# Score units taken two at a time, and five of thirteen summary tiles computed between them

**Trace summary.** One profiled execution on the slowest core, in us unless ns is written; L12 is line 12 of the kernel. 1 busy time (PEld: TensorE's weight loads), 2 busy tenths in 40 slices (PEclk: granted clock), 3 DMA queues, 4 the chain that ended last, 5 costly groups with the idle time before them and its releaser, 6 DMA issues. The chain is left out here.

```text
span 1483.8 us, 25737 instructions
## 1 busy us (share of the span) xinstructions
PE 1351.4 (91%) x9838; PEld 961.4 (65%) x9838; DVE 1051.1 (71%) x1921; ACT 833.3 (56%) x1176; POOL 385.2 (26%) x461
## 2 busy tenths in 40 slices
PE   3999999999999999999999799999899999767774
PEld 3747648548457467476484488888688888645552
DVE  4487596686785876976866667556556666569985
ACT  3494693783963945937838733433233333248875
POOL 1030232121211301321220124112122121237765
PEclk9999999999999999999999899999999999898875
DMA  7844916808628448269089383353523525100000
GB/s 213 280 184 140 329 56 209 328 5 282 252 62 305 171 119 316 104 198 330 10 260 308 102 212 91 86 139 96 127 75 79 144 74 133 58 1 8 15 8 28
DMA packets 118490, 220.26 MB, mean 148 GB/s; under 512 B 44168, under 2 KB 86352, under 8 KB 116336
## 3 DMA queue, kind: packets, MB, share of 16 engines
q1 hardware_dynamic: 117456, 216.21, 46.7%
q0 software_dynamic: 928, 2.62, 0.6%
HBM read 150.35 MB, written 68.45 MB: 147 GB/s over the span
## 5 line engine op out<-in xcount | busy, mean ns | idle before, releaser
L827 ACT ACTIVATE probs<-ps 128x1024 f32<-128x1024 f32 (+1 forms) x416 | 413.9, 1027 | 33.0 <-PE ps L695 33.0
L942 DVE TENSOR_SCALAR probs<-probs,prob_max 128x1024 f32<-128x1024 f32 (+1 forms) x416 | 335.8, 821 | 71.4 <-ACT probs L827 65.7
L712 PE MATMUL ps<-probs,vaug 128*32 128x256 f32 (+1 forms) x3328 | 264.2, 391 | 8.9 <-DVE probs L942 8.3
L695 PEld LDWEIGHTS ps<-qstk,kstk 64*128 64x128 f32 (+1 forms) x1664 | 120.1, 180 | 166.4 <-ACT probs L827 116.3
L695 PE MATMUL ps<-qstk,kstk 64*128 64x256 f32 (+1 forms) x1664 | 205.5, 327 | 3.8 <-ACT probs L827 2.8
L1224 ACT CAST h_hi<-hw 128x512 fp32r<-128x512 f32 x96 | 59.5, 620 | 205.1 <-DVE hw L1312 205.1
L1308 DVE TENSOR_TENSOR hu<-sg,wb 128x512 f32<-128x512 f32 x96 | 91.9, 958 | 85.3 <-ACT sg L1222 84.9
L1122 PE MATMUL ps<-xnT,whi_g 128*128 128x512 f32 x384 | 123.8, 404 | 13.7 <-POOL wlo_d L1356 7.4
L784 ACT ACTIVATE ek<-ps 128x256 f32<-128x256 f32 (+1 forms) x104 | 39.7, 382 | 159.1 <-PE ps L615 159.1
L1122 PE MATMUL ps<-xnT,whi_u 128*128 128x512 f32 x384 | 122.3, 400 | 6.0 <-DVE hw L1312 6.0
L1314 DVE TENSOR_TENSOR h_lo<-hw,h_hi 128x512 fp32r<-128x512 f32 x96 | 67.5, 703 | 65.9 <-ACT h_hi L1224 65.9
(11 more groups left out here) (234 smaller groups left out, 2658.5 us busy)
## 6 DMA issues: line engine op xcount, KB each, us to landing
kstk<-kparts SPq DMA_DIRECT2D x16, 3202.0 KB, 11.9
kparts<-kpart SPq DMA_DIRECT2D x64, 400.5 KB, 5.6
kparts<-kpart SPq DMA_DIRECT2D x64, 400.0 KB, 5.9
wb<-wT_rows SPq DMA_DIRECT2D x34, 384.0 KB, 5.4
ctxT_raw<-ctxT SPq DMA_DIRECT2D x16, 800.5 KB, 7.4
ctx<-ctx SPq DMA_DIRECT2D x8, 1536.0 KB
wb<-wT_rows SPq DMA_DIRECT2D x34, 256.0 KB, 5.1
qstk<-qparts SPq DMA_DIRECT2D x16, 512.0 KB, 4.6
```

The source lines that it names most:

```text
L695: mm = pe.matmul(ps[0:n, c:c + S], kstk[rows, h // 2, t * P:t * P + n], qstk[rows, h // 2, :], start=True, stop=True)
L712: mm = pe.matmul(ps[32 * j:32 * j + 32, c:c + S], vaug[0:n, t, h * VW:h * VW + 32], probs[0:n, u % PROBS, COL[j]:COL[j] + S], start=(t == ...
L827: act.activation(probs[0:n, u % PROBS, :], ps[0:n, c:c + 2 * BANK], ACT.Exp).then_inc(exp_done, 1)
L942: dve.tensor_scalar(probs[0:n, u % PROBS, :], probs[0:n, u % PROBS, :], PROB_MIN, w["prob_max"][0:n, c:c + 1], ALU.max, ALU.min).then_inc( ...
```

**Old kernel.**

| | before |
|---|---|
| time, median of 3 runs | 1482.06 us (1481.11 to 1482.65) |
| profiled execution: time, span | 1485.79 us, 1483.8 us |
| TensorE busy | 1351.4 us (91%) |
| VectorE busy | 1051.1 us (71%) |
| ScalarE busy | 833.3 us (56%) |
| GpSimd busy | 385.2 us (26%) |
| granted TensorE clock, 130 to 780 us | 1.00 |

**Computes.**

```python
# first cross attention, per batch element: x (256 x 256), ctx (1601 x 256), 16 heads of 16
scores = jnp.clip(jnp.einsum('bhsd,bhtd->bhst', q, k) / scale, -50.0, 50.0)
probs = jax.nn.softmax(jnp.where(attend, scores, -50.0), axis=-1)
ctx0 = jnp.einsum('bhst,bhtd->bhsd', probs, v)
# a feed-forward of 32 experts with 8 chosen, then the linear attention over the same context
k = feature_map(ctx @ Wk.T)                       # where(x > 0, x + 1, exp(x))
kv_summary = jnp.einsum('bhsd,bhse->bhde', k, v)  # v = ctx @ Wv.T
k_sum = k.sum(axis=-2)
# then attention by kv_summary and k_sum, and a ternary-weight feed-forward
```

**Patch.** TensorE issues the scores of two units, then the weighted products of two earlier units, then one summary piece. Tiles 0 to 5 of the summary stay in the front, 6 and 7 stand between the first scores, and 8 to 12 are cut into four pieces each: one half of phi's columns, one half of the context's columns, as four matmuls of 32 output rows. Their phi tiles are kept in the buffers of the tokens (`x_in`, `xnT`) and the third ring buffer until then. The context's last five tiles, and the next tokens, are loaded later; the product of summary and Wv moves from units 1 to 16 to units 42 to 51. The two early key chunks of the next element are issued together. The split keys are written to device memory once instead of twice and read back with a broadcast. The experts' loops are unrolled in the program, TensorE's wait for the cleared accumulators stands behind the first up step of the second half, and some buffers and waits at the passage to the experts move.

```diff
@@ -85,6 +85,9 @@
 SPLIT_AT, SPLIT_EVERY = 9, 2
 KWRITE = [(0, 800), (800, T - 800)]
 LAG = 3
+WHOLE = 8
+FRONT = 6
+CPIECE = [(0, P), (P, D + 1 - P)]
 PROBS = 4
 
 
@@ -107,9 +110,14 @@
 
 
 def load_context(sp, a, w, b):
-    sp.dma_start(w["ctx"][:, 0:NT - 1, 0:D],
-                 a["ctx_2048"][b, 0:(NT - 1) * P, :].rearrange("(n p) d -> p n d", p=P)).then_inc(w["ctx_in"], 16)
-    sp.dma_start(w["ctx"][0:TROWS[-1], NT - 1, 0:D], a["ctx_2048"][b, (NT - 1) * P:T, :]).then_inc(w["ctx_in"], 16)
+    sp.dma_start(w["ctx"][:, 0:WHOLE, 0:D],
+                 a["ctx_2048"][b, 0:WHOLE * P, :].rearrange("(n p) d -> p n d", p=P)).then_inc(w["ctx_in"], 16)
+
+
+def load_context_rest(sp, a, w, b):
+    sp.dma_start(w["ctx"][:, WHOLE:NT - 1, 0:D],
+                 a["ctx_2048"][b, WHOLE * P:(NT - 1) * P, :].rearrange("(n p) d -> p n d", p=P)).then_inc(w["ctx_rest"], 16)
+    sp.dma_start(w["ctx"][0:TROWS[-1], NT - 1, 0:D], a["ctx_2048"][b, (NT - 1) * P:T, :]).then_inc(w["ctx_rest"], 16)
 
 
 def load_turned(sp, a, w, b):
@@ -396,6 +404,7 @@
                 sp.dma_start(w["wq0"][:, :, :], halves(a["wq0T"])).then_inc(mats_in, 16)
                 sp.dma_start(mask_raw[:, :], a["maskT"]).then_inc(mats_in, 16)
                 load_context(sp, a, w, 0)
+                load_context_rest(sp, a, w, 0)
                 sp.dma_start(w["rw"][:, :, :], a["rwT"].rearrange("(k p) e -> p k e", p=P)).then_inc(w["rw_in"], 16)
                 sp.dma_start(w["wv1"][:, :, :], halves(a["wv1T"])).then_inc(mats_in, 16)
                 sp.dma_start(w["wo0"][:, :, :], a["wo0T"]).then_inc(mats_in, 16)
@@ -466,6 +475,11 @@
     PLACE = {u: n for n, u in enumerate(ITEMS)}
     PER = [len(range(s, len(ITEMS), 4)) for s in range(4)]
     OUT_BANK = 5
+
+    def phi_of(t):
+        if t < WHOLE:
+            return phi[:, t % 3, :]
+        return (x_in[:, 0, :], x_in[:, 1, :], xnT[:, 0, :], xnT[:, 1, :], phi[:, 2, :])[t - WHOLE]
 
     def use(b, what):
         n = PLACE[what]
@@ -539,15 +553,15 @@
                         sp.wait_ge(klo_done, b * 4 + half * 2 + q + 1)
                         for i in range(PARTS):
                             for r in range(2):
-                                sp.dma_start(kparts_dram[half, r, :, i, :, c:c + n].rearrange("e x t -> x e t"),
-                                             kpart[i][r * WIDE:(r + 1) * WIDE, c:c + n].bitcast(F32).unsqueeze(1)
-                                             .to_broadcast([WIDE, PARTS, n])).then_inc(kpart_out, 16)
+                                sp.dma_start(kparts_dram[half, r, i, :, c:c + n],
+                                             kpart[i][r * WIDE:(r + 1) * WIDE, c:c + n].bitcast(F32)).then_inc(kpart_out, 16)
 
                 def stack_keys(b, half):
                     sp.wait_ge(kpart_out, b * 256 + 128 * half + 128)
-                    sp.dma_start(kstk[:, half * HPAIRS:(half + 1) * HPAIRS, 0:T].bitcast(F32),
-                                 kparts_dram[half].rearrange("r e i (d m) t -> (r e i d) m t", m=HPAIRS)
-                                 ).then_inc(kstk_in[half], 16)
+                    for r in range(2):
+                        sp.dma_start(kstk[r * SROWS:(r + 1) * SROWS, half * HPAIRS:(half + 1) * HPAIRS, 0:T].bitcast(F32),
+                                     kparts_dram[half, r].rearrange("i (d m) t -> (i d) m t", m=HPAIRS).unsqueeze(0)
+                                     .to_broadcast([PARTS, PARTS * HD, HPAIRS, T])).then_inc(kstk_in[half], 16)
 
                 def stack_queries(b):
                     sp.wait_ge(qlo_done, b + 1)
@@ -589,13 +603,17 @@
                         load_turned(sp, a, w, b + 1)
                     stack_keys(b, 1)
                     if b + 1 < B:
-                        sp.wait_ge(kc_done, (b + 1) * NT)
+                        sp.wait_ge(kc_done, b * NT + WHOLE)
                         load_context(sp, a, w, b + 1)
-                        load_tokens(b + 1)
                     if b >= 1:
                         sp.wait_ge(x1_out, 16 * b)
                         sp.dma_start(x_res[:, :, :], a["x"][b].rearrange("(n p) d -> p n d", p=P)).then_inc(x_res_in, 16)
-                sp.wait_ge(kc_done, B * NT)
+                    if b + 1 < B:
+                        sp.wait_ge(kc_done, b * NT + WHOLE + 2)
+                        load_tokens(b + 1)
+                        sp.wait_ge(kc_done, (b + 1) * NT)
+                        load_context_rest(sp, a, w, b + 1)
+                sp.wait_ge(val_ready, B * NT)
                 sp.wait_ge(key_ready, B * 8)
                 expert_weights(sp, a, w["raw"], 0, w["raw_in"])
                 sp.wait_ge(w["r_out"], 32 * (B - 2))
@@ -603,6 +621,7 @@
                     for i in range(PARTS):
                         sp.dma_start(w["xnT"][i][0][:, :, e * S:(e + 1) * S].bitcast(F32), xr_dram[i, e]).then_inc(w["xr_in"], 16)
                 sp.wait_ge(w["wT_out"], 16 * (B - 2))
+                sp.wait_ge(kc_done, B * NT)
                 routing_rows(sp, w["wb0"], wT_dram, 0, w["wb_in"][0])
 
             @block.tensor
@@ -647,14 +666,28 @@
                 def summary(b, t):
                     pe.wait_ge(phi_ready, b * NT + t + 1)
                     if t == 0:
-                        pe.wait_ge(ctx_in, 32 * b + 32)
+                        pe.wait_ge(ctx_in, 16 * b + 16)
                         if b > 0:
                             pe.wait_ge(kv_stored, b)
                     n = TROWS[t]
                     for i in range(KT):
-                        mm = pe.matmul(bank(6 + i, D + 1), phi[0:n, t % 3, i * P:(i + 1) * P], ctx[0:n, t, :],
-                                       start=(t == 0), stop=(t == NT - 1))
+                        mm = pe.matmul(bank(6 + i, D + 1), phi_of(t)[0:n, i * P:(i + 1) * P], ctx[0:n, t, :],
+                                       start=(t == 0), stop=False, skip_group_check=True)
                     mm.then_inc(kc_done, 1)
+
+                def summary_piece(b, k):
+                    t, i, (c, m) = WHOLE + k // 4, k // 2 % 2, CPIECE[k % 2]
+                    if k == 0:
+                        pe.wait_ge(w["ctx_rest"], 32 * b + 32)
+                    if k % 4 == 0:
+                        pe.wait_ge(phi_ready, b * NT + t + 1)
+                    n = TROWS[t]
+                    for j in range(4):
+                        mm = pe.matmul(ps[32 * j:32 * j + 32, (6 + i) * BANK + c:(6 + i) * BANK + c + m],
+                                       phi_of(t)[0:n, i * P + 32 * j:i * P + 32 * j + 32], ctx[0:n, t, c:c + m],
+                                       start=False, stop=(t == NT - 1), skip_group_check=True)
+                    if k % 4 == 3:
+                        mm.then_inc(kc_done, 1)
 
                 def turn_tokens(b):
                     s = wait_bank(b, ("xturn", 0))
@@ -679,9 +712,9 @@
                     half, t, g = u // UH, u % UH // 2, u % 2
                     if u == 0:
                         pe.wait_ge(qstk_in, b * 32 + 32)
-                        pe.wait_ge(kstk_in[0], b * 16 + 16)
+                        pe.wait_ge(kstk_in[0], b * 32 + 32)
                     if u == UH:
-                        pe.wait_ge(kstk_in[1], b * 16 + 16)
+                        pe.wait_ge(kstk_in[1], b * 32 + 32)
                     if u < 2:
                         for s in (2 * u, 2 * u + 1):
                             pe.wait_ge(bank_free[s], (b + 1) * PER[s])
@@ -729,7 +762,7 @@
                                 project_out(pe, w, ps, b - 1, OUT_BANK)
                         else:
                             values(b, i)
-                            if i >= 2:
+                            if 2 <= i < FRONT + 2:
                                 summary(b, i - 2)
                         if b >= 2:
                             if n == 7:
@@ -742,30 +775,34 @@
                                 pe.wait_ge(w["r_kept"], b - 1)
                                 route_select(pe, w, ps, b - 2, 4, ST)
                     scores(b, 0)
-                    summary(b, NT - 2)
+                    summary(b, FRONT)
                     scores(b, 1)
-                    summary(b, NT - 1)
-                    for u in range(2, UNITS + LAG):
+                    summary(b, FRONT + 1)
+                    for u in range(2, UNITS + LAG, 2):
                         if u < UNITS:
                             scores(b, u)
-                        if u >= LAG:
-                            weighted(b, u - LAG)
-                        if u == 4:
+                            scores(b, u + 1)
+                        for v in range(max(u - LAG, 0), min(u - LAG + 2, UNITS)):
+                            weighted(b, v)
+                        if u // 2 - 1 < 4 * (NT - WHOLE):
+                            summary_piece(b, u // 2 - 1)
+                        if u == 46:
                             pe.wait_ge(kc_copied, b + 1)
                             for kt in range(KT):
                                 for i in range(KT):
```

(47 more changed lines are left out.)

**After the run.** Run time went up by 95.4%.

| | before | after |
|---|---|---|
| time, median | 1482.36 us (1481.11 to 1483.15) | 2896.35 us (2880.26 to 2910.43) |
| ratio to before | | 1.954 (95% interval 1.943 to 1.964) |
| profiled execution: time, span | 1485.79 us, 1483.8 us | 2894.23 us, 2892.5 us |
| TensorE busy | 1351.4 us (91%) | 1377.6 us (48%) |
| ScalarE busy | 833.3 us (56%) | 836.8 us (29%) |

A forecast was written before the change was run, and what follows sets the result against it. TensorE was taken to bound the front, ScalarE's exponentials the score loop, VectorE its units 30 to 50. Terms -35 + 22 - 4 - 3 = -20 gave 1462 us; predicted 1460 us, range 1437 to 1480.

The forecast's parts named there:

- The front: Keys, values and summary ahead of the score loop, TensorE-bound: five summary tiles fewer save 4.35 us per element, 35 in all.
- The loop: Score units, two a turn: exponential waits for a later-freed slot, 2.18 us instead of 2.01; 16 pairs, 22 us lost in all.
- the key-value product that was moved late: Score loop: moving it frees about 1.5 us near the start, costs VectorE about 1 near the end; -4 us.
- VectorE's stretch: Score loop, units 30 to 50: VectorE sets the pace, 17.46 of 18 us busy, so pairing was not charged there.
- The clearing between the expert halves: Between expert halves: TensorE's 6.2 us wait for a clearing now overlaps the first matmuls, -3 us.
- the unrolled loops: Expert loops, unrolled in the program: taken as nothing in the sum.
- The strongest way to a slower kernel: Score loop: pieces and tile switches keep TensorE busy 2.5 us a pair, costing 64 us, ending at 1504; slower given 0.09.

**Why the prediction was wrong.**

A gain of 20 us to about 1460 us was forecast, and the kernel took 2896 us. The main cause is the way in which the split keys are read back from device memory into the stacked tile `kstk`. This is the step that failed: the forecast left the changed transfers out of its sum, at nothing and without a reason, and they cost 1383 us. The change writes one copy to device memory instead of two, and reads each half back with two transfers whose source begins with a repeat of size 2. The kernel before with this alone took 2864.86 us against 1482.2; the changed kernel with the transfers put back took 1500.38.

What makes these reads slow is their outermost size of 2. With two real copies, laid apart so that the dimension of 2 stays outermost and no byte is read twice, the kernel before took 2944.82 us; with the repeat of 2 written as separate transfers of 32 partitions each, over the same single copy, the changed kernel took 1535.77. While the engines waited for such a read, the 16 DMA engines were busy 0.13 of the time, the share of two of them, though no view shows the single engines, and moved 32 GB/s, against 307 GB/s in the kernel before while it read a half with one transfer of 128 partitions. A half of the keys could be used 110 us after its issue, where it had landed after 11.9 us. TensorE waited for it twice per element, 1369 us over eight elements; the queries' transfers stood behind the keys in the queue, so about half of this is put down to the queries' tile. The saving of 26 MB of writes was real (68.45 to 42.22 MB), and no run shows a gain in time from it.

The Trainium skill, "DMA: Bandwidth & Descriptors", section "Why a DMA increments its semaphore by 16 and not by 1", states that a transfer runs on the largest number of engines up to 16 that divides the slowest dimension, other than 1, of both its sides. By that rule these reads run on two engines; the trace agrees, with a DMA share of 0.13 where two of 16 make 0.125. The same page of the Trainium skill, "Rules for kernel authors", names this case: a leading zero-stride repeat of c copies confines a transfer to at most c engines. The run with two real copies, 2944.82 us, shows that it takes no zero stride.

The other steps are judged on the changed kernel with the transfers put back (1500.38 us against 1481.97 before), where a gain of 20 us was forecast and 18 were lost. The parts below are from the profiled executions, whose spans are 14.3 us apart: the score loops gave 39.5 more, the stretches between them 18.8 less, the start 1.0 more, the experts and the tail 7.4 less.

- The front, the keys, values and summary ahead of an element's score loop, from which five summary tiles were taken: forecast 4.35 us less per element, 35 in all. The price of the tiles was right: from an element's first value matmul to its first scores TensorE took 38.40 us and a wait, against 42.68. What the forecast left out took a third of it back. TensorE now waits for the queries' transfer, about 0.75 us in most elements and 12.0 over the eight, where the kernel before shows one such wait of 1.0; and more of the last units' products stood behind the last exponential, 4.26 us instead of 3.60. So the time between the last exponential of one element and the first of the next fell by 2.6 to 3.1 us for most elements, and by 18.8 over the seven such stretches.
- The loop, in which TensorE now takes two units a turn: that the exponential of the odd unit would wait for a buffer freed only behind the second scores was right. A fifth buffer took this wait away, and 26 us with it. The size was off. Two units took 2.28 us, not 2.18: 1.08 from the exponential to the scores, 0.43 to the weighted products, 0.77 to the next exponential. The exponential itself (1.01), the step from the scores to the weighted products (0.43) and one unit's weighted products (0.64) make 2.08 of this, so the hand-overs between the engines took about 0.2 us and not 0.1. The loop grew by 4.2 to 4.5 us in most elements and by 39.5 in all, where 22 was forecast, less 4 for the key-value product that was moved late. The first two elements lost more, 6.7 and 5.5 us: TensorE had waited 5.59 and 1.90 us for the queries just before, and its granted clock over these loops was 0.95 and 0.98, where it was 1.00 before the change. What moving the key-value product gave, no run separates: the first eleven exponentials took 13.07 us instead of 13.36, with the cost of the pairing in it.
- VectorE's stretch: the loop from unit 30 to 50 was counted as already at VectorE's pace, so that pairing would cost nothing there. In the kernel before only eight exponentials ran at that pace, 2.33 us for two against 2.28 after; the nine behind them stood back to back in 8.94 us. That about 16 pairs pay for the pairing came out right by luck: eleven other exponentials, at the loop's start, were slow already.
- The clearing between the expert halves: the wait fell from 6.2 to 3.1 us as forecast. The span from the first expert matmul to the end fell by 7.4, in which the unrolled loops, taken as nothing, may have a part that no run separates.
- The strongest way to a slower kernel, TensorE full with pieces at 2.5 us a turn, did not happen: a turn took 2.28 us, and 2.10 with the fifth buffer, pieces and all.

So even without the transfers the pairing cost more than the moved tiles gave, by 39.5 against 18.8 us in attention. With the fifth buffer as well, the kernel took 1474.1 us, 8 less than before.

**What to carry to other kernels.**

Price every changed transfer by its outermost dimension, and not by its bytes alone: here half the written bytes came with reads at a DMA share of 0.13, and cost 1383 us. Both ways that were measured without an outermost 2 were fast: the repeat inside the write, as the kernel before has it (a half landed in 11.9 us), and separate transfers for the copies (the median of the four landed in 14.1 us). When two steps of a pipeline are merged into one turn, look at each ring of buffers again: a ring of four that was deep enough for single units made every second exponential wait 0.25 us.

**What the runs showed of the hardware.**

- Four reads of 32 partitions over a single copy held the DMA engines busy 0.94 of a stretch and moved 219 GB/s, where one read of 128 partitions was at 0.87 and 307 GB/s; the changed kernel took 1535.77 us with the four and 1500.38 with the one. The copy that is read twice and the shape of the transfers both differ here, and no run separates them.
- A slow transfer holds up what is issued behind it: the issue of two later transfers of 128 KB took up to 49.52 us, where about 1.3 us is seen in the kernel before. The profile then puts the wait down to the later transfer.
- In the waits, with TensorE idle, its granted clock fell to 0.50, the lower of its two levels; the first scores behind a wait took 0.80 us where 0.50 is seen at full clock.
